# Another set-up for a fused attention and mixture-of-experts kernel: norms of x by bn_stats, K scaled from PSUM, mask on ScalarE

## What was changed

x's mean and variance come from `bn_stats` and `bn_aggr` for each of 16 blocks; the inverse roots of x's 16 variances and of the second MLP layer's one are found in one chain over 17 columns. The scaling of xn is shared by VectorE and ScalarE, two blocks of each four. K stays in PSUM: ScalarE squares it from there, and VectorE scales it from there. `wq` and the mask are made on ScalarE and no more on GpSimd. The second MLP layer's matmuls stand among those of K and V. Experts 2 and 3 are split on GpSimd after K is scaled; expert 3 is turned after K, and `prepare(1)` goes to the end of a step. The wait of VectorE for all splits moves to the first scores.

```diff
@@ -113,6 +113,7 @@
...
         madd = sb("madd", [P, NB, KEYS])
+        neg_col = sb("neg_col", [P, 1])
         b2r = sb("b2r", [P, H])
...
@@ -139,7 +140,7 @@
...
         Pb = shared(p_space, 0, 2, H, KEYS)
-        squares = shared(p_space, 0, NB, D)
+        x_bst, x_mv = shared(p_space, 0, NB, 6), shared(p_space, NB * 6, NB, 2)
         ksq = shared(p_space, H * KEYS, NB + 1, DH)
...
@@ -402,16 +403,12 @@
...
             nc.gpsimd.memset(row_index[:, :, :], 0).then_inc(const_made, 1)
+            nc.gpsimd.memset(neg_col[:, :], NEG).then_inc(const_made, 1)
             nc.gpsimd.memset(dest_ring[:, :], 0).then_inc(const_made, 1)
...
             nc.gpsimd.tensor_scalar(wkv_sb[:, :], wkv_sb[:, :], gcol[:, 0:1], None, ALU.mult).then_inc(w_scaled, 1)
-            nc.gpsimd.tensor_scalar(wq_sb[:, :], wq_sb[:, :], gcol[:, 0:1], None, ALU.mult).then_inc(w_scaled, 1)
-            pool.wait_ge(w_scaled, 2)
-            pool.wait_ge(dma_mask, 16)
-            nc.gpsimd.tensor_scalar(madd[:, :, 0:S], mask_u8[:, :, :], 1.0, -NEG, ALU.subtract, ALU.mult).then_inc(mask_made, 1)
             def split_expert(e):
...
@@ -422,7 +419,6 @@
...
                     pool.wait_ge(expert_split, 4 * e + 2 * k + 2)
-            pool.wait_ge(mask_made, 1)
             split_expert(0)
...
@@ -431,8 +427,11 @@
...
             pool.wait_ge(null_made, 2)
-            for e in EARLY[1:]:
+            split_expert(1)
+            pool.wait_ge(k_normed, NB // 4)
+            for e in EARLY[2:]:
                 split_expert(e)
+            pool.wait_ge(mask_made, 1)
             pool.wait_ge(nullb_made, 1)
...
@@ -507,6 +506,8 @@
                 send_result(r, r % RING)
+        ma, va, ta, ra = (stat[:, k, 0:NB] for k in range(4))
         def down_bank(e):
...
@@ -539,35 +540,50 @@
...
             nc.scalar.activation(hA[:, :], hA[:, :], ACT.Silu).then_inc(mlp_active, 1)
-            for g in range(NB // 4):
-                b = slice(4 * g, 4 * g + 4)
-                act.wait_ge(x_centred, g + 1)
-                nc.scalar.activation(squares[:, b, :], xn[:, b, :], ACT.Square).then_inc(x_squared, 1)
+            act.dma_start(wo_sb[:, :, :], wout.rearrange("(t p) n -> p t n", p=P)).then_inc(dma_wo, 16)
+            act.wait_ge(dma_wq, 48)
+            nc.scalar.activation(wq_sb[:, :], wq_sb[:, :], ACT.Copy, scale=gcol[:, 0:1]).then_inc(w_scaled, 1)
+            act.wait_ge(const_made, CONSTS)
+            act.wait_ge(dma_mask, 16)
+            nc.scalar.activation(madd[:, :, 0:S], mask_u8[:, :, :], ACT.Identity, bias=neg_col[:, 0:1], scale=-NEG).then_inc(mask_made, 1)
             for at in (0, DH):
...
             act.dma_start(router_sb[:, :], router_w).then_inc(dma_rows, 16)
-            act.dma_start(wo_sb[:, :, :], wout.rearrange("(t p) n -> p t n", p=P)).then_inc(dma_wo, 16)
-            keep_expert(act, 0)
+            act.wait_ge(x_stats, 1)
             for g in range(NB // 4):
+                for b in range(4 * g + 2, 4 * g + 4):
+                    last = nc.scalar.activation(xn[:, b, :], xs[:, b, :], ACT.Identity, bias=ma[:, b:b + 1], scale=ra[:, b:b + 1])
+                last.then_inc(x_shifted, 1)
+            def keep_xT(g):
                 act.wait_ge(x_turned, g + 1)
                 nc.scalar.activation(xnT[:, g * 512:(g + 1) * 512], bank[g % 4][:, :], ACT.Copy).then_inc(xT_kept, 1)
-            for g in range(NB // 4):
-                act.wait_ge(k_kept, g + 1)
+            def keep_v(g):
+                act.wait_ge(kv_made, g + 1)
                 kv = bank[g % 4][:, :].rearrange("p (b n) -> p b n", b=4)
                 nc.scalar.activation(V[:, 4 * g:4 * g + 4, :], kv[:, :, DH:2 * DH], ACT.Copy).then_inc(v_kept, 1)
+                nc.scalar.activation(ksq[:, 4 * g:4 * g + 4, :], kv[:, :, 0:DH], ACT.Square).then_inc(k_squared, 1)
+            keep_xT(0)
+            keep_expert(act, 0)
+            keep_xT(1)
             act.wait_ge(mlp_normed, 2)
             nc.scalar.activation(hA[:, :], hA[:, :], ACT.Silu).then_inc(mlp_active, 1)
-            act.wait_ge(k_kept, NB // 4)
+            keep_v(0)
+            keep_xT(2)
+            keep_v(1)
+            keep_xT(3)
             act.wait_ge(dma_scales, 16 * SCALE_DMAS)
-            nc.scalar.activation(ksq[:, :, :], kraw[:, :, :], ACT.Square).then_inc(k_squared, 1)
-            for e in EARLY[1:]:
+            nc.scalar.activation(ksq[:, NB, :], kraw[:, NB, :], ACT.Square)
+            keep_v(2)
+            keep_v(3)
+            for e in EARLY[1:-1]:
                 keep_expert(act, e)
-            act.wait_ge(null_turned, 1)
-            nc.scalar.activation(null_out[:, :], bank[7][0:H, 0:D], ACT.Copy).then_inc(null_kept, 1)
             act.wait_ge(kq_made, 1)
...
@@ -578,6 +594,9 @@
...
                 last.then_inc(kT_odd_kept, 1)
+            keep_expert(act, EARLY[-1])
+            act.wait_ge(null_turned, 1)
+            nc.scalar.activation(null_out[:, :], bank[7][0:H, 0:D], ACT.Copy).then_inc(null_kept, 1)
             def square_y(k):
...
@@ -642,9 +661,8 @@
...
                 exp(3, 2)
+                keep_q(1)
                 prepare(0)
-                keep_q(1)
-                prepare(1)
                 keep_pT(0)
...
@@ -654,6 +672,7 @@
...
                 keep_pT(3)
+                prepare(1)
             run_steps(act, step)
...
@@ -731,58 +750,65 @@
-            ma, va, ta, ra = (stat[:, k, 0:NB] for k in range(4))
             dve.wait_ge(const_made, CONSTS)
...
             for g in range(NB // 4):
-                b = slice(4 * g, 4 * g + 4)
                 dve.wait_ge(dma_x[g], 16)
-                own(nc.vector.tensor_reduce(ma[:, b], xs[:, b, :], AX_X, ALU.add))
-                own(nc.vector.tensor_scalar(ma[:, b], ma[:, b], 1.0 / D, None, ALU.mult))
-                nc.vector.tensor_tensor(xn[:, b, :], xs[:, b, :], spread(ma[:, b], D), ALU.subtract).then_inc(x_centred, 1)
-            for g in range(NB // 4):
-                b = slice(4 * g, 4 * g + 4)
-                dve.wait_ge(x_squared, g + 1)
-                last = nc.vector.tensor_reduce(va[:, b], squares[:, b, :], AX_X, ALU.add)
+                for b in range(4 * g, 4 * g + 4):
+                    last = nc.vector.bn_stats(x_bst[:, b, :], xs[:, b, :])
+                own(last)
+                for b in range(4 * g, 4 * g + 4):
+                    last = nc.vector.bn_aggr(x_mv[:, b, :], x_bst[:, b, :])
             own(last)
-            own(nc.vector.tensor_scalar(va, va, 1.0 / D, EPS, ALU.mult, ALU.add))
-            own(rsqrt(ra, va, ta, own))
-            for g in range(NB // 4):
-                b = slice(4 * g, 4 * g + 4)
-                nc.vector.tensor_tensor(xn[:, b, :], xn[:, b, :], spread(ra[:, b], D), ALU.mult).then_inc(x_normed, 1)
             dve.wait_ge(mlp_turned, 1)
...
             own(nc.vector.tensor_tensor(hA[:, :], bank[7][:, 0:P], mlp_r[:, 2, :], ALU.add))
-            layer_norm_small(3)
+            own(nc.vector.bn_stats(bst[:, :], hA[:, :]))
+            own(nc.vector.bn_aggr(bmv[:, :], bst[:, :]))
+            vx, tx, rx = (stat[:, k, 0:NB + 1] for k in range(1, 4))
+            nc.vector.tensor_scalar(vx[:, NB:NB + 1], bmv[:, 1:2], EPS, None, ALU.add)
+            own(nc.vector.tensor_scalar(va, x_mv[:, :, 1], EPS, None, ALU.add))
+            own(rsqrt(rx, vx, tx, own))
+            nc.vector.scalar_tensor_tensor(ma, x_mv[:, :, 0], -1.0, ra, ALU.mult, ALU.mult).then_inc(x_stats, 1)
             for g in range(NB // 4):
-                dve.wait_ge(kv_made, g + 1)
-                kv = bank[g % 4][:, :].rearrange("p (b n) -> p b n", b=4)
-                nc.vector.tensor_copy(kraw[:, 4 * g:4 * g + 4, :], kv[:, :, 0:DH]).then_inc(k_kept, 1)
+                for b in range(4 * g, 4 * g + 2):
+                    last = nc.vector.tensor_scalar(xn[:, b, :], xs[:, b, :], x_mv[:, b, 0:1], ra[:, b:b + 1], ALU.subtract, ALU.mult)
+                last.then_inc(x_normed, 1)
+            own(nc.vector.tensor_scalar(hA[:, :], hA[:, :], bmv[:, 0:1], rx[:, NB:NB + 1], ALU.subtract, ALU.mult))
+            nc.vector.tensor_tensor(hA[:, :], hA[:, :], mlp_r[:, 3, :], ALU.mult).then_inc(mlp_normed, 1)
+            vk, tk, rk = (stat[:, 4 + k, 0:NB + 1] for k in range(3))
+            def sum_k(g):
+                b = slice(4 * g, 4 * g + 4 if g < NB // 4 - 1 else NB + 1)
+                dve.wait_ge(k_squared, g + 1)
+                return nc.vector.tensor_reduce(vk[:, b], ksq[:, b, :], AX_X, ALU.add)
             dve.wait_ge(mlp_turned, 2)
             nc.vector.tensor_copy(hB[:, :], bank[7][:, 0:P]).then_inc(mlp_kept, 1)
+            sum_k(0)
             dve.wait_ge(mlp_made, 2)
             nc.vector.tensor_tensor(hrev[:, :], bank[7][:, 0:H], b2r[:, :], ALU.add).then_inc(mlp_kept, 1)
+            sum_k(1)
             dve.wait_ge(mlp_turned, 3)
             nc.vector.tensor_copy(hrevT[:, 0:P], bank[7][0:H, 0:P]).then_inc(hrev_made, 1)
-            dve.wait_ge(k_squared, 1)
+            sum_k(2)
```

(66 more changed lines are left out.)

## The computation

```python
def _L0_cond_ref(x, mask, ...):                      # x: 16 x 128 x 128, 16 heads of 64, one shared K and V head
    xn = ln(x, g_norm)
    q = (xn @ Wq).reshape(b, n, HEADS, DIM_HEAD).transpose(0, 2, 1, 3)
    kv = xn @ Wkv
    k, v = (kv[..., :DIM_HEAD], kv[..., DIM_HEAD:])
    k = jnp.concatenate([nk, k], axis=1)             # a null key and value from cond_64 in front
    v = jnp.concatenate([nv, v], axis=1)
    q = l2norm(q) * q_scale
    k = l2norm(k) * k_scale
    sim = jnp.einsum('bhid,bjd->bhij', q, k) * SCALE
    bias = rel_pos_bias(n, w0, b0, g0, w1, b1, g1, w2, b2, q.dtype)   # silu(ln()) twice, then @ w2 + b2
    sim = sim + jnp.concatenate([null_bias, bias], axis=-1)
    sim = where(causal or not mask, neg, sim)
    attn = jax.nn.softmax(sim, axis=-1)
    out = attn @ v
    return ln(out.reshape(b, n, HEADS * DIM_HEAD) @ Wout, g_out)

def _L0_ffn_ref(x, ...):                             # H 128, I 352, 7 routed experts, top 2
    out = _expert(x, sg, su, sd)                     # (silu(h @ g.T) * (h @ u.T)) @ d.T
    for e in range(E_ROUTED):
        out = out + w[..., e:e + 1] * _expert(x, rg[e], ru[e], rd[e])
    return out

x = x + _L0_ffn_ref(_L0_cond_ref(x, mask, ...), ...)
```

## The kernel as it stood

| | before |
|---|---|
| time, median of 3 runs | 476.39 us (474.61 to 478.66) |
| profiled execution, its own time | 478.46 us |
| its span | 476.7 us |
| mean granted TensorE clock | 0.914 |
| busy TensorE matmul / VectorE / ScalarE / GpSimd | 363.0 / 334.5 / 267.5 / 273.9 us |
| chain that ended last: TensorE / VectorE | 59% / 23% of the span |

### Profiler output for the unedited kernel

The page is one execution under the profiler, slowest core; times in us unless marked ns, Lnnn a source line. Parts: engine busy times, 40 slices in busy tenths (PEclk is TensorE's granted clock), DMA queues, the critical chain, the costliest instruction groups (busy, mean ns, idle before and its releaser), DMA issues.

```text
span 476.7 us, 10080 instructions
## 1 busy us (share of the span) xinstructions
PE 363.0 (76%) x2917; PEld 300.2 (63%) x2918; DVE 334.5 (70%) x1065; ACT 267.5 (56%) x889; POOL 273.9 (57%) x283
## 2 busy tenths in 40 slices
PE   0018685699999999999999947818952999999940
PEld 0017574566777776777777635718952998998940
DVE  2986956799999999999999956574530555555524
ACT  1115444878888888889888862314530454444410
POOL 5813755488888888878878721207773144344440
PEclk9999787899999999999999988558995999999995
DMA  6511759000000000000000000001112122112109
GB/s 182 151 52 47 226 118 142 0 2 2 1 2 2 1 3 0 2 3 1 1 3 1 2 1 1 0 0 45 52 56 57 31 61 61 51 50 57 48 14 257
DMA packets 32263, 21.29 MB, mean 45 GB/s; under 512 B 4288, under 2 KB 30938, under 8 KB 32222
## 3 DMA queue, kind: packets, MB, share of 16 engines
q1 hardware_dynamic: 24928, 14.23, 12.7%
q0 software_dynamic: 2240, 4.23, 2.6%
q10 hardware_dynamic: 5054, 2.33, 1.9%
HBM read 12.95 MB, written 8.21 MB: 44 GB/s over the span
## 4 chain that ended last, share of the span: by engine, by line
PE 59%; DVE 23%; issue 5%; DMA 4%; POOL 4%; ACT 3%; ACTq 1%; POOLq 0%; DVEq 0%
PE bank L1051 44%; PE bank L1048 15%; DVE rn L718 3%; DVE norm_in L717 3%; POOL sent_rows L495 2%; DVE stat L743 2%; DMA xnT<-result_rows 2%; DVE norm_in L712 1%; DMA q_space<-in_L_cond_g_dram 1%; DVE norm_in L716 1%; DVE rn L714 1%; ACT p_space L605 1%; DVE biasm_space L784 1%; DVE stat L717 1%; DVE xn L744 1%
## 5 line engine op out<-in xcount | busy, mean ns | idle before, releaser
L605 ACT ACTIVATE p_space<-p_space,low 128x129 f32<-128x129 f32 x256 | 99.2, 393 | 5.9 <-DVE low L863 5.9
L446 POOL TENSOR_TENSOR biasm_space<-bias,madd 128x516 f32<-128x516 f32 x64 | 75.5, 1190 | 4.5 <-issue 4.5
L462 POOL TENSOR_TENSOR p_space<-p_space,inv 128x516 f32<-128x516 f32 x64 | 66.3, 1046 | 20.4 <-DVE inv L871 20.4
L859 DVE SCALAR_TENSOR_TENSOR p_space<-bank,rn,biasm_space 128x129 f32<-128x129 f32 x256 | 71.7, 343 | 5.0 <-PE bank L1051 4.2
L501 POOL DMA_INDIRECT result_rows<-oT_space,dest_ring x38 | 37.3, 983 | 61.6 <-DVE dest_ring L1031 58.6
L676 ACT ACTIVATE biasm_space<-bank 128x384 f32<-128x384 f32 x54 | 26.5, 491 | 55.4 <-PE bank L1048 55.4
L454 POOL TENSOR_TENSOR sq<-q_space 128x512 f32<-128x512 f32 x32 | 33.4, 1044 | 33.3 <-ACT q_space L596 33.3
L605 ACT ACTIVATION_READ_ACCUMULATOR p_space<-p_space,low 128x1 f32 x256 | 48.8, 190 | 0.0
L1048 PE MATMUL bank<-ident,p_space 128*128 128x128 f32 (+1 forms) x272 | 46.3, 286 | 1.4 <-POOL p_space L462 1.4
L1051 PE MATMUL bank<-DT,biasm_space 128*128 (+1 forms) x324 | 45.6, 277 | 1.3 <-ACT biasm_space L676 1.3
L1051 PE MATMUL bank<-GH,yh 128*128 (+1 forms) x108 | 40.5, 375 | 7.5 <-DVE yl L1002 7.5
(11 more groups left out here) (203 smaller groups left out, 773.9 us busy)
## 6 DMA issues: line engine op xcount, KB each, us to landing
sent_rows<-fill_row SPq DMA_DIRECT2D x1, 2470.0 KB, 17.2
q_space<-sent_rows SPq DMA_DIRECT2D x38, 65.0 KB, 1.9
xs<-in_x_dram SPq DMA_DIRECT2D x4, 256.0 KB, 6.6
bias<-bias_rows SPq DMA_DIRECT2D x1, 1024.0 KB, 6.0
xn<-result_rows SPq DMA_DIRECT2D x4, 256.0 KB, 5.6
xnT<-result_rows ACTq DMA_DIRECT2D x4, 256.0 KB, 6.2
out_dram<-xs SPq DMA_DIRECT2D x4, 256.0 KB, 3.0
o_space<-in_L_ffn_rd_dram SPq DMA_DIRECT2D x5, 176.0 KB, 3.4
```

The source lines that it names most:

```text
L446: nc.gpsimd.tensor_tensor(biasm[:, b % 2, heads, :], bias[:, heads, :], madd[:, b:b + 1, :].to_broadcast([P, HC, KEYS]), ALU.add).then_inc ...
L462: nc.gpsimd.tensor_tensor(v, v, spread(inv[:, p, heads], KEYS), ALU.mult).then_inc(p_normed, 1)
L605: last = nc.scalar.activation(v, v, ACT.Exp, bias=low[:, b % 2, h:h + 1], accum_out=den[:, b % 2, h:h + 1])
L859: last = nc.vector.scalar_tensor_tensor(Pb[:, q, h, :], src, rn[:, q, h:h + 1], biasm[:, q, h, :], ALU.mult, ALU.add)
```

## Measured

New time over old: 0.9706, so faster.

The changed kernel takes 462.9 us (median of 4 runs, 462.57 to 463.28) against 477.21 us for the kernel before (median of 4 runs, 474.61 to 478.66): a ratio of 0.9706, 95% interval 0.9668 to 0.9745, or 14.3 us less. The mean granted TensorE clock is 0.914 in both profiled executions.

A forecast was written before the change was run, and what follows sets the result against it. The set-up, about 60 us in which TensorE mostly waits for one chain, was taken as the bound the change acts on; minus 12.5, plus 1, minus 5 to 6, plus 1 to 2 sum to about minus 16: 460 us, range 453 to 467.

The forecast's parts named there:

- the set-up's gain would reach the end nearly whole: Set-up to end: attention keeps TensorE over 90% busy, so what the about 60 us set-up saves should arrive nearly whole.
- First term: Set-up, x's norms: mask on ScalarE and bn_stats make xn ready about 23 us instead of 35.8, minus 12.5 us.
- The K and V stretch, tied to ScalarE, plus 1 us: Set-up, K and V: ScalarE now also squares K and keeps expert 0 inside the stretch, plus 1 us.
- Second term: K's inverse-root chain: only expert 1's split beside it, K's copy and late wide square gone, minus 5 to 6 us.
- Third term: Start of attention: splits of experts 2 and 3 after K delay GpSimd's first mask add, plus 1 to 2 us.
- The way to the other side: Attention: TensorE's granted clock falls once work starts earlier, eating the whole gain, about 482 us; slower by over 1%: 0.02.

## Review

### Why the prediction was right, and where a step of it missed

The prediction was 460 us in a range of 453 to 467, a gain of about 16 us; the kernel took 462.9, a gain of 14.3 us. **The main cause of the gain is that the chain from x to the first queries became 13.6 us shorter (queries at 46.3 instead of 59.9 us), and its largest single piece is the mask, which no longer keeps GpSimd busy for 7.6 us beside VectorE.** With the mask and the scaling of wq moved to ScalarE alone the kernel before gained 5.1 us (471.0), its queries 7.4 us; with them put back on GpSimd the changed kernel lost 4.5 us (467.4), its queries 7.2 us. Of those 7.2 to 7.4 us wq's scaling holds 1.0: that is what VectorE's operations beside it lost, against 6.2 us for the one beside the mask. With x's norms put back as they were the changed kernel lost 4.5 us (467.4; queries 3.3 us later), with K copied, squared and summed in one piece again 4.0 us (466.9; queries 2.2 us later).

Those three pieces make 12.7 of the 13.6 us at the queries. But 1.9 of the 12.7 are not theirs: TensorE's last work ahead of the queries (expert 3's turns and the null product) took 3.6 to 3.9 us at granted clocks of 0.71 to 0.80 in these three kernels, and 3.17 us at 0.92 in the changed one. One point earlier, at the first turn of K, the three are 6.8, 2.5 and 1.4 us, together 10.7 of the 15.1 us by which K is turned sooner (39.48 instead of 54.58); the splits of experts 2 and 3, moved behind K's scaling, are 2.1 more. The 2.3 us left have no run of their own. By the medians the three pieces make 13.0 of the 14.3 us, but a shift of 1 to 3 us that goes with the clock is in each and can't be taken out.

**That the set-up's gain would reach the end nearly whole: right.** The lead in the profiled executions is 13.6 us at the first queries, 15.7 and 17.9 when the squares of the first and the second step's queries are summed, 14.8 at the third and the fourth step, and 15.7 in the span. The 17.9 is partly lent: experts 5 and 7 are turned at the end of a step now, and the third step pays for it.

**First term, xn turned at about 23 us, minus 12.5: right,** at 22.9, minus 12.9. Its reason was right too. In the changed kernel with the mask back on GpSimd, VectorE's operation on 16 columns took 5.86 us instead of 0.17 and ended within 0.03 us of the mask. The Trainium skill, "SBUF — State Buffer", section "Who interferes with whom", says that a `tensor_scalar` on SBUF can enter a mode that needs a port pair shared with GpSimd, and that whoever comes second waits for the other's whole instruction; this trace agrees for that operation, 5.86 us against 0.17, while bn_stats, bn_aggr and an addition from PSUM ran through.

**The K and V stretch, tied to ScalarE, plus 1 us: too small, and for another reason.** From the first turns of xn to the last K and V product the kernel before took 7.4 us (35.79 to 43.15), the changed one 9.9 (22.89 to 32.83): plus 2.6. The reason given was that ScalarE now squares K and keeps expert 0 inside the stretch. With x's norms put back ScalarE still did both there, and the stretch took 7.3 us. What that kernel lacks is ScalarE's share in the shift of xn: in the changed kernel it shifts eight blocks until 25.06 us, and only then keeps the first turned ones. This is also why x's norms, 5.3 us at the turns, are worth only 2.5 at the first turn of K.

**Second term, K's chain shorter by 5 to 6 us: nearly right,** 11.4 us became 6.7 between the last K and V product and the first turn of K, minus 4.8. One piece of it was missed: that scaling K from PSUM would cost what it did, 4.4 us. It took 2.48. Four cases tell how: from the copy in SBUF with splits on GpSimd beside it 4.39 us; from the copy with no split beside it 2.49; from PSUM without splits 2.48; from PSUM with splits beside it 2.48. Either the PSUM source or the quiet GpSimd would have been enough. The same section of the Trainium skill has a VectorE instruction with two SBUF inputs contend with a GpSimd instruction that reads SBUF, and one with a single SBUF input, outside the modes that need the shared pair, not; these four numbers agree.

**Third term, splits after K, plus 1 to 2 us, with queries at about 43 us: the step that failed.** The queries came at 46.3 us. GpSimd's first mask add follows the start of the queries by 2.0 us, as before (2.1), so nothing was lost there. What the sum put at nothing is the stretch on TensorE from the first turn of K to the queries: 5.3 us before, 6.8 after, plus 1.5. K's turns themselves became 1.7 us shorter in it (they no longer wait for the scaling), but expert 3's turns and the null product, moved behind them, now stand ahead of the queries, 43.13 to 46.30 us, 3.2 us. So the 3.3 us between 43 and 46.3 are, within rounding, this 1.5, the 1.6 that the K and V stretch took over its 1, and the 0.7 by which K's chain shrank less than the middle of 5 to 6, less the 0.4 that the first term gave more. Nor would putting that work back have won it all: with both put ahead of K and the splits let run at once, the queries came only 1.05 us sooner, because K's chain beside the splits grew by 1.9 us, and the kernel took 463.7 us. The set-up's gain at the queries was therefore 13.6 us and not the 17 that queries at 43 meant. That the total still came within 2 us of the forecast 16 is in part luck: in the last steps of attention the changed kernel needed 29.05 us at a granted clock of 0.88, where its close relatives with the mask, x's norms or K's part put back needed 31.7 to 31.9 at 0.78 to 0.79.

**The way to the other side, a falling clock that eats the gain: it did not come.** The mean granted clock is 0.914 before and after, and it is 1.00 in both kernels from 111 to 250 us, the middle of attention. Only smaller differences go with the clock: for equal work the changed kernel needed 1.8 us more in the first steps (at 0.87 against 1.00), and 2.7 us less in the last ones (at 0.88 against 0.79), than the kernels with the mask, x's norms or K's part put back.

### What to carry to other kernels

A tiny operation that takes microseconds can be a wait: look for what another engine began before it and ends with it, and move that, before making the arithmetic shorter. An item taken off a chain is worth what it frees at the next common point, so put the sum together at that point (here the first queries) and list everything each engine has in front of it there, also what the change has moved in. If single parts differ by 1 to 3 us in a kernel of this length, compare the granted clock of equal stretches before a part is given the credit.

### What the runs showed of the hardware that was not expected

Two operations of one kind behave differently beside GpSimd: in the changed kernel with the mask put back on GpSimd, while it was being made, a `tensor_scalar` on one column took 0.15 us at 19.22 us, and the next one, on 16 columns, took 5.86. Nor did every such operation wait for the whole of GpSimd's: in the kernel before, one on 4 columns began at 14.57 us beside the scaling of wq (14.41 to 17.24 us) and was done in 0.97 us. The next one, at 16.90 us, ended at 17.28 us, with that scaling.

```profile
14.41 2.83 POOL L410 TENSOR_SCALAR wq_sb<-wq_sb,gcol 128x1024 f32<-128x1024 f32 x1
```

```profile
14.57 0.97 DVE L743 TENSOR_SCALAR stat<-stat 128x4 f32<-128x4 f32 x1
...
16.90 0.38 DVE L743 TENSOR_SCALAR stat<-stat 128x4 f32<-128x4 f32 x1
```

The Trainium skill, "SBUF — State Buffer", section "Who interferes with whom", has the second comer blocked for the whole instruction; the 5.86 and the 0.38 us agree, the 0.97 us do not, and GpSimd's spans in a profile are rough.

The granted clock differs between nearly equal programs, at the same place of their work. The stretch between the sums of squares of the first and the second step's queries took 12.9 us at 0.87 in the changed kernel, and 11.1 us at 1.00 in the profiled executions of four others (the changed kernel with the mask, K's part or x's part put back, and with expert 3 and the splits early). In the last steps of attention, from the sum of squares of the queries of step 15, the last, to the last product with Wout, it was the reverse: 29.05 us at 0.88 in the changed kernel, and 31.7 to 31.9 us at 0.78 to 0.79 in the same four. The kernel before took 29.35 us there, that with the mask moved alone 29.5, and the changed one with the old step order 29.2, all at 0.88. Each of these is one execution. What decides which of the two a kernel gets was not tried; it is 1.8 and 2.7 us, as much as one of the parts above.
